# Refilling a slot by eight transfers of 512 KB in place of four of 1 MB, in a gated graph layer

## The diff under test

Each band of a slot is brought in by two transfers of 512 KB, groups 0 to 7 and then groups 8 to 15, and each queue goes through its two bands for the first half of the groups before it takes the second half. The count that VectorE waits for doubles with it; the first slot's two column halves keep theirs under a name of its own.

```diff
--- before.py
+++ after.py
@@ -49,7 +49,10 @@
     RAW = 2
     RING = 4
     HALVES = 2
-    CHUNK_INC = 16 * QUADS
+    PARTS = 2
+    PART = GROUPS // PARTS
+    CHUNK_INC = 16 * QUADS * PARTS
+    HALF_INC = 16 * QUADS
     HALF = COLS // 2
     WARM_UP = 10
     EPS = 1e-5
@@ -253,9 +256,11 @@
 
             def load_chunk(t, q):
                 slot = q % RAW
-                for h in SP_BANDS:
-                    sp.dma_start(raw[LANES * h:LANES * (h + 1), slot, :, :],
-                                 adj_v[h, t, :, :, q * COLS:(q + 1) * COLS]).then_inc(raw_in[slot], 16)
+                for k in range(PARTS):
+                    part_of = slice(k * PART, (k + 1) * PART)
+                    for h in SP_BANDS:
+                        sp.dma_start(raw[LANES * h:LANES * (h + 1), slot, part_of, :],
+                                     adj_v[h, t, :, part_of, q * COLS:(q + 1) * COLS]).then_inc(raw_in[slot], 16)
 
             def next_chunk(t, q):
 
@@ -332,7 +337,7 @@
                 q, k = divmod(s, PIECES_CHUNK)
                 if first and q == 0:
                     if k % (PIECES_CHUNK // HALVES) == 0:
-                        ve.wait_ge(half_in[k // (PIECES_CHUNK // HALVES)], CHUNK_INC)
+                        ve.wait_ge(half_in[k // (PIECES_CHUNK // HALVES)], HALF_INC)
                 elif k == 0:
                     ve.wait_ge(raw_in[q % RAW], chunk_count(t, q))
                 if first and s == RING - 1:
@@ -519,9 +524,11 @@
 
             def load_chunk(t, q):
                 slot = q % RAW
-                for h in ACT_BANDS:
-                    act.dma_start(raw[LANES * h:LANES * (h + 1), slot, :, :],
-                                  adj_v[h, t, :, :, q * COLS:(q + 1) * COLS]).then_inc(raw_in[slot], 16)
+                for k in range(PARTS):
+                    part_of = slice(k * PART, (k + 1) * PART)
+                    for h in ACT_BANDS:
+                        act.dma_start(raw[LANES * h:LANES * (h + 1), slot, part_of, :],
+                                      adj_v[h, t, :, part_of, q * COLS:(q + 1) * COLS]).then_inc(raw_in[slot], 16)
 
             def next_chunk(t, s, last):
```

## The computation

```
agg = adj @ x                                  # 8192 x 8192 by 8192 x 128
msg = relu(agg @ W_msg.T + b_msg)
gi = msg @ W_ih.T + b_ih ; gh = x @ W_hh.T + b_hh
r = sigmoid(i_r + h_r) ; z = sigmoid(i_z + h_z) ; n = tanh(i_n + r * h_n)
out = layernorm(x + (1 - z) * n + z * x)       # over the 128 features
```

## The kernel as it stood

| quantity | before |
|---|---|
| median of 3 runs | 899.93 us (899.42 to 900.1) |
| the profiled execution's own time | 899.06 us |
| its span in the profile | 897.3 us |
| granted clock of TensorE, mean | 0.992 |
| busy: PE, DVE, POOL, ACT | 860.6, 785.2, 785.5, 617.1 us |
| DMA | 281.68 MB, mean 314 GB/s |

### Profiler output for the unedited kernel

How to read it: one execution, slowest core, us unless ns; L and a number is a source line. 1 busy time by engine, 2 the same in 40 slices (tenths; PEclk the granted TensorE clock), 3 DMA queues, 4 the chain that set the end, 5 groups by cost and what they waited for, 6 DMA issues and landing times.

```text
span 897.3 us, 12427 instructions
## 1 busy us (share of the span) xinstructions
PE 860.6 (96%) x3372; PEld 624.8 (70%) x3372; DVE 785.2 (88%) x738; ACT 617.1 (69%) x647; POOL 785.5 (88%) x330
## 2 busy tenths in 40 slices
PE   3889998999999999999999999999999999999995
PEld 1457676777777777777777777777777777777774
DVE  3688898898989899898989989898898989899793
ACT  1356766677776777767677777767777676777773
POOL 3579898799998989999898999989899998989992
PEclk9899999999999999999999999999999999999998
DMA  9999999899999999999999999999999999999930
GB/s 253 355 339 330 297 340 326 281 334 329 321 355 332 328 308 342 332 312 360 329 329 311 342 337 323 344 330 330 305 334 333 315 366 320 340 311 340 325 95 24
DMA packets 151741, 281.68 MB, mean 314 GB/s; under 512 B 5031, under 2 KB 18734, under 8 KB 151726
## 3 DMA queue, kind: packets, MB, share of 16 engines
q1 hardware_dynamic: 78454, 144.98, 49.4%
q10 hardware_dynamic: 73272, 136.52, 45.3%
HBM read 277.29 MB, written 4.19 MB: 314 GB/s over the span
## 4 chain that ended last, share of the span: by engine, by line
PE 86%; DMA 4%; DVE 3%; ACTq 2%; POOL 1%; ACT 1%; issue 1%; POOLq 0%; DVEq 0%
PE ps_odd L781 10%; PE ps_odd L793 10%; PE ps_odd L782 10%; PE ps_even L781 10%; PE ps_even L782 10%; PE ps_even L793 10%; PE ps_odd L776 8%; PE ps_even L776 8%; DMA raw<-in_adj 4%; DVE turned L348 2%; PE ps_m L833 2%; POOL low L699 1%; ACT high L545 1%; ACTq L505 1%; PE ps_z L800 1%
## 5 line engine op out<-in xcount | busy, mean ns | idle before, releaser
L699 POOL TENSOR_TENSOR low<-turned,high 128x1024 fp32r<-128x1024 f32 (+1 forms) x256 | 754.2, 2966 | 80.4 <-PE ps_odd L793 28.8
L348 DVE STREAM_TRANSPOSE turned<-raw 128x2048 f32<-128x2048 f32 x256 | 581.7, 2292 | 76.1 <-DMA raw<-in_adj 73.6
L545 ACT ACTIVATE high<-turned 128x1536 fp32r<-128x1536 f32 (+1 forms) x256 | 408.5, 1596 | 193.5 <-POOL low L699 111.7
L781 PE MATMUL ps_even<-high,x_low 128*128 128x512 f32 x384 | 193.3, 503 | 2.2 <-ACT high L545 2.2
L781 PE MATMUL ps_odd<-high,x_low 128*128 128x512 f32 x384 | 193.6, 504 | 0.1
L782 PE MATMUL ps_even<-high,x_high 128*128 128x512 f32 x384 | 152.4, 397 | 0.0
L555 ACT ACTIVATE ps_high<-high 128x512 f32<-128x512 f32 x192 | 116.0, 604 | 51.1 <-DVE low L356 40.8
L782 PE MATMUL ps_odd<-high,x_high 128*128 128x512 f32 x384 | 151.0, 393 | 0.0
L356 DVE TENSOR_TENSOR low<-turned,ps_high 128x512 fp32r<-128x512 f32 x192 | 125.2, 652 | 5.4 <-PE ps_even L793 3.7
L793 PE MATMUL ps_odd<-low,x_high 128*128 128x512 f32 x384 | 109.2, 392 | 1.2 <-POOL low L699 1.2
L793 PE MATMUL ps_even<-low,x_high 128*128 128x512 f32 x384 | 109.1, 392 | 0.0
(11 more groups left out here) (145 smaller groups left out, 600.0 us busy)
## 6 DMA issues: line engine op xcount, KB each, us to landing
raw<-in_adj SPq DMA_DIRECT2D x126, 1024.0 KB, 12.3
raw<-in_adj ACTq DMA_DIRECT2D x126, 1024.0 KB, 13.4
rows<-in_x SPq DMA_DIRECT2D x16, 256.0 KB, 10.0
out<-work SPq DMA_DIRECT2D x15, 256.0 KB, 9.3
raw<-in_x ACTq DMA_DIRECT2D x8, 256.0 KB, 10.3
raw<-in_x SPq DMA_DIRECT2D x8, 256.0 KB, 9.1
raw<-in_adj SPq DMA_DIRECT2D x4, 512.0 KB, 13.0
raw<-in_adj ACTq DMA_DIRECT2D x4, 512.0 KB, 13.8
```

The source lines that it names most:

```text
L348: nc.vector.transpose(dst, src).then_inc(piece_turned, 1)
L545: nc.scalar.activation(highs[s % HALVES][:, 0:n * ROWS], turned[:, s % RING, 0:n, :].rearrange("p b r -> p (b r)"), ACT.Copy).then_inc(hig ...
L699: nc.gpsimd.tensor_tensor(lows_of[s % HALVES][:, 0:n], turned[:, s % RING, :, :].rearrange("p b r -> p (b r)")[:, 0:n], highs[s % HALVES][ ...
L781: nc.tensor.matmul(ps[:, :], x_block(x_low, x_low_last, s, b), rhs, start=False, stop=False)
```

## Expected

The prediction took PE and the DMA engines to be at their limit together. Adding 0 for the issues and about 2 us for small packets gave 902 us, a little slower, 8 times in 10 between 897 and 914.

## On the chip

New time over old: 1.0134, so slower.

| quantity | before | after |
|---|---|---|
| median of 4 runs (before: the three above and one more) | 899.67 us (897.39 to 900.1) | 911.67 us (909.26 to 912.9) |
| ratio, 95% interval | | 1.0134 [1.0111, 1.0157] |
| span of the profiled execution | 897.3 us | 911.1 us |

The change makes the kernel 1.3% slower, by 12.0 us.

The account below looks back on a forecast made before the run.

Parts of the forecast that it names:

- two things run at their limit together: Steady state: PE busy 52.00 of 52 us, DMA share 0.99 and 1.01; faster refill gives little, slower can cost.
- the small packets take up to 24 us of the DMA engines: DMA engines: 4032 added completion packets at 95 ns each cost 0 to 24 us, a tenth taken, about 2 us.
- two more issues are 0.78 us of ScalarE: ScalarE, per slot: two issues of 390 ns before the rounding, covered by 0.98 us waits for GpSimd; cost 0.
- The way to the other side: First tiles: alternating bands land loads earlier, the 4.7 us of PE gaps shrink by two thirds: 897 us; faster: chance 0.22.

## Review

### Why the prediction held its direction and range, and why its size and mechanism were off

The forecast was 902 us (897 to 914), a little slower; the kernel took 911.67 us, 12.0 us slower where 2 us had been forecast. That the time lies in the range is in part luck: all that the forecast set above the old time was the price of small packets, and the loss came from something else.

**The main cause.** The first transfer of a queue is too short. With halves, SyncE's queue has drained its first 512 KB about 4.4 us after a slot becomes free, and its second transfer, though issued at 0.7 us, does not then flow at full rate: 123 GB/s from 4 to 5 us, where the queue moved 185 GB/s before. ScalarE's queue follows with 117 GB/s from 5 to 6 us (188 before). Together the two move 320 and 277 GB/s in these two microseconds, where the kernel before moved 366 and 377 GB/s, and the slot is full 14.93 us after it was freed and no longer 14.30 us. With the same eight transfers, but cut into 896 and 128 KB, the first transfer outlasts that time: the dip goes, a slot is full after 14.22 us, and the kernel takes 903.27 us, 0.44% over its kernel before [0.16, 0.71] in place of 1.34% [1.11, 1.57]. So by these times about two thirds of the loss is the short first transfer.

**How 0.6 us becomes 12 us.** A slot goes round: load, wait until VectorE comes to it, four transposes. The means over tiles 2 to 15 were 14.30 + 1.10 + 10.94 = 26.34 us before and 14.93 + 0.96 + 10.87 = 26.76 us after. Two slots bring four chunks, so a tile takes two such rounds: 0.84 us more, 12.6 us over 15 tiles, where the profiled spans differ by 13.8 us. PE shows the same: 208 and 209 matmuls in two stretches of 52 us before, 205 and 203 after. With the cut into 896 and 128 KB a round took 26.35 us in the profile, as before the change: there the loss of these tiles was gone.

**The step that two things run at their limit together, so that a slower refill can cost.** Right, and what made the direction right: TensorE had no gap in the steady state and VectorE waited for the slot 73.6 us in all; that wait became 89.0 us.

**The step that the small packets take up to 24 us of the DMA engines, of which a tenth shows.** This is the step that failed. The number of these packets, which count the transfers' completion, was right, 4032; their price was taken from the mean spacing of all packets, 95 ns. With the cut into 896 and 128 KB the same 4032 cost some 3 us of engine time, 12 ns each. What slowed the engines was the thin flow behind the first transfer, for which the forecast had no term: with halves the packets take 882.9 us of each engine, cut into 896 and 128 KB they take 852.8 us, at one and the same number of packets. The Trainium skill ("DMA: Bandwidth & Descriptors", section "Anatomy of one DMA — SWDGE (gpsimd) path"), on transfers that GpSimd issues, calls the semaphore write itself essentially free on trn2; the 12 ns here, on the queues of SyncE and ScalarE, agree with it.

**The step that two more issues are 0.78 us of ScalarE and are covered by its waits for GpSimd.** The size was low: the four issues end 2.30 us after the slot became free, two ended at 1.12 us, so 1.18 us. That they are mostly covered holds: ScalarE's rounding stood 59.5 us longer behind issuing and waited 62.4 us less for GpSimd, and idle work of 0.82 us for each slot in that place, with the transfers untouched, gave a ratio of 1.0014 [0.9986, 1.0041]. With ScalarE's bands alone in halves, which has all of the extra issuing and hardly a dip, the kernel took 902.66 us, 0.51% more [0.30, 0.71]. The remaining third of the loss is of that size, so the extra issuing may be its source; this is not shown, since the idle work is too short and its interval too wide.

**The way to the other side, that loads by turns land earlier.** Not seen: in the first tiles PE is busy 49.44 and 49.70 of 52 us, against 49.79 and 49.46 before.

**What stays open.** Why SyncE's second transfer does not flow fully at 4.4 us was not shown. With SyncE's bands alone in halves, beside ScalarE's transfers of 1 MB, it even began only at 5.2 to 5.3 us; where a store in front made the first 512 KB last until 5.3 us, it followed at once. ScalarE's queue, split alone, had next to no dip: its first 512 KB lasted until 5.1 us. Splitting SyncE's bands alone cost more (916.05 us, 2.1%) than the whole change, at about the same time to a full slot, 14.91 us. Its loss sits in the same place, since a round took 26.84 us, 0.5 us more than before; why it is larger is not explained. Whether it matters that the bands come by turns was not tried.

### What to carry to other kernels

This slot is refilled just in time and used only when it is full. Cutting its transfers finer brought nothing, as no engine uses a part sooner, and it cost time where the first transfer of a queue did not last until the next one flowed. Look at the data rate in slices of some 0.4 us from the moment a buffer becomes free: a load that arrives late with the DMA engines at a share of 1.0 shows its gap there, and not in the busy share. If finer cuts are wanted, try a long first one: here it took back two thirds of the loss.

### What the runs showed of the hardware that was not expected

- One queue alone moved 209 GB/s (four transfers of 1 MB) and 214 GB/s (eight of 512 KB), where two queues with the same rows of 2 KB moved 314 GB/s over the whole kernel; a packet then took 151 ns in place of 90 ns, at a DMA share of about 1 in both. The Trainium skill ("DMA: Bandwidth & Descriptors", section "Rules for kernel authors") says that spreading DMAs over the issuing engines doesn't help bandwidth; here the measurement differs: with all loads of the loop from one queue the kernel took 1348.14 us, from two 898.28 us.
- The first packet of a load started 1.0 us after SyncE's issue (0.17 to 1.15 us after the slot became free), ScalarE's, issued at the same time, 1.7 to 2.0 us after it (medians of the slots that no store precedes).
- On one queue eight transfers of 512 KB were some 3% faster than four of 1 MB (1313.3 and 1348.14 us); on two queues the same cut was 1.3% slower.
